# Making the feed-forward gate behind the last projection and applying it at the output

## The chip, the cores and the metric

The kernel runs on eight cores of one Trainium2 chip. Cores 0 to 3 lie on one die, cores 4 to 7 on the other. Each core works alone on one half of the tokens of one batch element; the cores exchange nothing. The metric is the device time of the slowest core, in microseconds, as a median over runs.

## The reference: one conditioned transformer block

The input x has shape (4, 512, 256) and the condition c has shape (4, 256). With LN a layer norm (eps 1e-6, weight and bias) and 16 heads of 16 channels, everything in float32:

```
ada = silu(c) @ w_ada + b_ada          # six parts of 256: shift, scale, gate; twice
sh_msa, sc_msa, g_msa, sh_mlp, sc_mlp, g_mlp = split(ada, 6)
h = LN1(x) * (1 + sc_msa) + sh_msa
qkv = (h @ w_qkv + b_qkv) * gamma_qkv
x = x + gamma1 * g_msa * gamma_attn_out * (softmax(q k^T / 4) v @ w_proj + b_proj)
h = LN2(x) * (1 + sc_mlp) + sh_mlp
mlp = gelu_tanh(h @ w_fc1 + b_fc1) @ w_fc2 + b_fc2      # 256 -> 1024 -> 256
x = x + gamma2 * g_mlp * mlp
```

The two gates, gamma1 * g_msa and gamma2 * g_mlp, are one value per channel and batch element. The second one scales the feed-forward output; it can be put into w_fc2 and b_fc2 ahead of the product, or be multiplied in behind it.

## The kernel before

**Tiling.** A core reads all 512 tokens of its batch element as four tiles X of 128 tokens by 256 channels, since keys and values need all of them; its own 256 queries are the first two tiles (QT = 2). Channels are two tiles of 128 (KT = 2), the hidden width 1024 is eight tiles (FT = 8). The heads are worked in four groups of four. Plain float32 products run in several passes; where a product is split into a high and a low part (w1_high, w1_low, w2_high, w2_low, UH and so on), float32r products of the parts, high by high, low by high and high by low, replace them.

**Stages.** Layer norm and the first part of ada; the q, k and v products; then 16 steps of attention (four groups by four key tiles). A step forms scores (L536, L538), ScalarE turns them into exponentials (L733), and TensorE multiplies by the values (L555). Beside this run the row maxima of later groups (L463, reduced by DVE in L859, split into two parts in L868 and L869, turned by TensorE in L516) and the normalisation of finished groups (L571, L876, L880). Behind the steps come the projection with the first residual (L578, L366), the second layer norm (DVE L891 to L898), its turn (L599), fc1 (L609), GELU (ScalarE L762, DVE L922 for the low part) and fc2 (L620).

**What sets the order.** Each engine has its own program; semaphores connect them. TensorE, ScalarE and DVE all walk through one list that `attention_order` writes: `PRELUDE`, then the steps, with extra work put beside a step by `BESIDE`, then a closing part that ends with the last projection and "ada". POOL and SP have straight programs of their own. SP issues all transfers: inputs first, then the rows of the third and fourth head groups, then the two output tiles (L351).

**The gates.** ("gates",) stands beside step 3. TensorE multiplies the widened silu(c) by both gate parts of w_ada at once, 2 x 256 columns into bank W (L371, two float32 products, recorded as four). ScalarE copies the 512 columns to `gates` in SBUF (L717); gate1 and gate2 are its halves. POOL, when it has split w_fc1 (L1016, L1019), makes gate1 (L1025, L1026), puts it into w_proj and b_proj and adds x (L1028 to L1033); then it makes gate2 (L1035, L1036) and gbias2 = gate2 * b_fc2 (L1038). Then, for each of eight tiles of w_fc2, it multiplies the tile by gate2 (L1042), copies the high part (L1043) and subtracts for the low part (L1044). The last of them releases `w2_split`, for which TensorE waits ahead of the fifth fc1 tile.

**From the last projection on.** TensorE makes the ada columns of the second layer norm (L360), then five 128-column products that only keep it busy (L377, WARM_NORM2), then turns the normalised tiles (L599). ScalarE computes the deviations (L661), loads the table for GELU through a one-element activation (L657), and waits for `affine`, which DVE's LAB (L782) releases; it then writes the channels of the first tile as H2H and H2 (L755) while DVE writes the second (L907). TensorE's fc1 starts when all four high parts are there. DVE makes the low parts (L913), waits for gbias2 (`bias2_ready`) and adds it to the residual, XB (L918). At the end DVE adds XB to each fc2 result (L928), and SP sends the tile.

On POOL and DVE, `link` makes an engine wait for its own instruction before the next one that reads its result.

Of the kernel before, what the change touches and what calls it, by code (L numbers as in the profile page):

```python
# [12 lines left out]
ALU = mybir.AluOpType  # L13
# [3 lines left out]
P = 128  # L17
# [9 lines left out]
G = 4  # L27
# [32 lines left out]
def attention_order():  # L60

    order = []
    issued = [0]

    def maxima(upto):
        while issued[0] < min(upto, G * QT * PAIRS):
            order.append(("max", issued[0]))  # L70
            g, i = divmod(issued[0], QT * PAIRS)
            if i == QT * PAIRS - 1:
                order.append(("max_split", g))
            issued[0] += 1

    for stage in PRELUDE:
        if isinstance(stage, int):
            maxima(issued[0] + stage)
        else:
            order.append(stage)  # L80
    for s in range(STEPS):
        g, kt = divmod(s, TT)
        order.append(("scores", s))
        maxima(min(issued[0] + (2 if s == 3 else 1), MAXIMA_BY[min(s, len(MAXIMA_BY) - 1)]))
        if s >= 2 and s % 2 == 0:
            order += [("values", s - 2), ("values", s - 1)]
        if kt == 2 and g < G - 1:
            order.append(("max_turn", g + 1))
        order.extend(BESIDE.get(s, ()))
        if kt == 0 and g >= 1:  # L90
            order.append(("o_copy", g - 1))
        if kt == 1 and g >= 1:
            order.append(("o_turn", g - 1))
            order.append(("o_norm", g - 1))
        if kt == 2 and g == G - 1:
            order.append(("a_turn", 0))
        maxima(MAXIMA_BY[min(s, len(MAXIMA_BY) - 1)])

    order += [("values", STEPS - 2), ("base", 0), ("values", STEPS - 1), ("o_copy", G - 1), ("base", 1),
              ("o_turn", G - 1), ("o_norm", G - 1), ("proj", 0), ("proj", 1), ("a_turn", 1), ("last_proj",), ("ada",)]  # L100
    return order


def project(*units):
# [4 lines left out]
PRELUDE = (*project(0), ("rows", 0), *project(1), ("rows", 1), *project(2), *project(3), 1, ("rows", 2), 1,  # L109
           ("rows", 3), *project(K_MID), *project(Q_MID), ("v", 0), ("v", 1), 2, *project(KQ_LAST), ("place",),  # L110
           ("place_rows",), ("max_turn", 0), 1)
BESIDE = {0: (("take", KQ_LAST), ("v", 2)), 1: (("v", 3),), 3: (("gates",),)}
MAXIMA_BY = (7, 8, 8, 10, 11, 12, 12, 14, 15, 16)
ORDER = attention_order()


LATE_STEP = 10

WARM_INPUTS, WARM_NORM1, WARM_NORM2 = 16, 1, 5

SAME = 64

# [21 lines left out]
def block_program(nc, x, cols, rows, w_qk, w_v, w_proj, w_fc1, w_fc2, w_ada, out):  # L144
    with ExitStack() as ctx:
        def sb(name, shape, dt=F32):
            return ctx.enter_context(nc.sbuf_tensor(name, shape, dt))
# [42 lines left out]
        OS = sb("OS", [P, 2, NQ])  # L190
        rden = sb("rden", [P, QT, GH])
        AQ, AT = sb("AQ", [P, QT, C]), sb("AT", [P, KT, NQ])
        gates = sb("gates", [P, 2, C])
        gate1, gate2 = gates[:, 0, :], gates[:, 1, :]
        gbias1, gbias2 = sb("gbias1", [P, C]), sb("gbias2", [P, C])
        wpg = sb("wpg", [P, KT, C])

# [23 lines left out]
        MAX_TURN_BANKS = [ST[0], W, W, W]  # L221
        ATT_BANKS = [(W, W), (ST[0], MX[2])]
        TURN2_BANKS = [(ST[0], ST[1]), (MX[2], O)]
        FC1_BANKS = [W, MX[3], ST[0], ST[1], MX[2], O]


# [128 lines left out]
        def _(pe):  # L355
# [62 lines left out]
            for stage, *a in ORDER:  # L418
# [61 lines left out]
                if stage == "v":  # L480
# [9 lines left out]
                        pe.wait_ge(full_ready[KQ_LAST], 1)  # L490
                        pe.wait_ge(high_ready[KQ_LAST], 1)
                    values_of(t)
                if stage == "gates":

                    pe.wait_ge(silu_ready, 2)
                    pe.wait_ge(ada_rest_in, 16)
                    pe.wait_ge(max_copied, 2)
                    of_both = wada[:, :, :].rearrange("p k (s c) -> p k s c", c=C)[:, :, G_MSA:G_MLP + 1:G_MLP - G_MSA, :]
                    products(W[:, :].rearrange("p (s c) -> p s c", s=2), lambda k: silu_wide[:, k, :],
                             lambda k: of_both[:, k, :, :]).then_inc(gate_done, 1)  # L500
                if stage == "ada":

                    for part in range(2):
# [88 lines left out]
                        pe.wait_ge(done, value)  # L592
                        projection(KT - 1, t).then_inc(projected, 1)

            keep_warm(WARM_NORM2, MX[3])
            for t in range(QT):
                pe.wait_ge(normed2, t + 1)
                for k in range(KT):
                    pe.transpose(TURN2_BANKS[t][k][:, 0:P], NRM[:, t, k * P:(k + 1) * P],  # L599
                                 ident[:, :]).then_inc(turned2, 1)  # L600
            pe.wait_ge(affine, 2)
            pe.wait_ge(w1_split, 1)
            pe.wait_ge(h2_high, KT * QT)

# [46 lines left out]
        def _(act):  # L651
# [45 lines left out]
            for stage, *a in ORDER:  # L697
                if stage == "take" or stage == "project" and a[1] == KT - 1 and a[0] != KQ_LAST:
                    u = a[0]
                    act.wait_ge(qk_done, UNIT_ORDER.index(u) + 1)  # L700
                    scaled(HIGH, u, g_high, b_high, high_ready)
                    scaled(FULL, u, g_whole, b_whole, full_ready)
                    if u == 0:
                        weights(wqk_in, wqk[:, :, HALVED * P:UNITS * P], 0)
                if stage == "place":
                    act.wait_ge(spare_ready, 1)
                    act.wait_ge(placed, 1)
                    act.activation(KP[:, PAIRS, :], PLACE_BANKS[0][:, :], ACT.Identity,
                                   bias=spare[:, 0:1]).then_inc(act_placed, 1)
                    act.wait_ge(placed, 3)  # L710
                    act.activation(QP[:, PAIRS:2 * PAIRS, :].rearrange("p s n -> p (s n)"), PLACE_BANKS[PAIRS][:, :],  # L711
                                   ACT.Copy).then_inc(act_placed, 1)
                if stage == "v":
                    copy_values(a[0])
                if stage == "gates":
                    act.wait_ge(gate_done, 1)
                    act.activation(gates[:, :, :].rearrange("p s c -> p (s c)"), W[:, :], ACT.Copy).then_inc(gate_raw, 1)  # L717
                if stage == "max_turn":
                    g = a[0]
                    act.wait_ge(max_turned, g + 1)  # L720
                    if g >= 2:
                        act.wait_ge(scored, 2 * TT * (g - 1))
                    act.activation(MR[:, g % 2, :], MAX_TURN_BANKS[g][:, 0:NQ], ACT.Copy).then_inc(max_copied, 1)
                if stage == "scores":
                    s = a[0]
                    if s == 2:
                        act.wait_ge(pair_ready, SLOTS // G * 2)
                    if s >= 4:
                        act.wait_ge(valued, s - 3)
                    for e in range(2):  # L730
                        u = 2 * s + e
                        act.wait_ge(scored, u + 1)
                        act.activation(probabilities(s)[:, PAIRS * e:PAIRS * (e + 1), :].rearrange("p j n -> p (j n)"),  # L733
                                       score_bank(u)[:, :], ACT.Exp).then_inc(exped, 1)
                if stage == "o_copy":
                    g = a[0]
                    act.wait_ge(valued, TT * (g + 1))
                    if g >= 2:
                        act.wait_ge(o_turned, g - 1)
                    act.activation(OS[:, g % 2, :], O[:, 0:NQ], ACT.Copy).then_inc(o_copied, 1)  # L740
                    if g == G - 1:
                        load_table(ACT.Sqrt)
                if stage == "a_turn":
                    k = a[0]
                    own = slice(P if k == KT - 1 else 0, NQ)
                    act.wait_ge(a_turned, QT * (k + 1))
                    act.activation(AT[:, k, own], ATT_BANKS[k][1][:, own], ACT.Identity, bias=vb[:, k:k + 1],
                                   scale=col("v_g", k)).then_inc(a_ready, 1)
            deviations(QT, 2)
            load_table(ACT.Gelu_apprx_tanh)  # L750
            act.wait_ge(affine, 2)
            for dst, done in ((H2H[:, 0, 0, :], h2_high), (H2[:, 0, :], h2_act)):
# [13 lines left out]
        def _(dve):  # L766
# [158 lines left out]
            dve.wait_ge(x1_biased, QT)  # L925
            for t in range(QT):
                dve.wait_ge(fc2_done, t + 1)
                dve.tensor_tensor(Y[:, t, :], MX[t][:, 0:C], XB[:, t, :], ALU.add).then_inc(y_ready, 1)  # L928

        @block.gpsimd  # L930
        def _(pool):
# [100 lines left out]
                pool.wait_ge(x_in[t], 16)  # L1032
                ins = pool.tensor_tensor(XB[:, t, :], X[:, t, :], gbias1[:, :], ALU.add)  # L1033
            ins.then_inc(biased, 1)
            link(pool.tensor_tensor(gate2[:, :], gate2[:, :], RW[:, ROW_AMLP, :], ALU.add))  # L1035
            link(pool.tensor_tensor(gate2[:, :], gate2[:, :], RW[:, ROW_G2, :], ALU.mult))  # L1036
            pool.wait_ge(w2_in, 16)
            pool.tensor_tensor(gbias2[:, :], gate2[:, :], RW[:, ROW_B2, :], ALU.mult).then_inc(bias2_ready, 1)  # L1038
            pool.wait_ge(rows_in_place[2], 16 * 12)
            pool.wait_ge(rows_in_place[G - 1], 16 * 12)  # L1040
            for m in range(FT):
                link(pool.tensor_tensor(w2[:, m, :], w2[:, m, :], gate2[:, :], ALU.mult))  # L1042
                link(pool.tensor_copy(w2_high[:, m, :], w2[:, m, :]))  # L1043
                ins = pool.tensor_tensor(w2_low[:, m, :], w2[:, m, :], w2_high[:, m, :].bitcast(F32), ALU.subtract)  # L1044
            ins.then_inc(w2_split, 1)

# [72 lines left out]
```

## Time and profile before

| what | value |
|---|---|
| time, median of 3 runs | 83.78 us (83.5 to 84.07) |
| the profiled execution | 84.25 us, its longest span 82.4 us (core 2) |
| spans of the cores | 81.1 to 82.4 us |
| busy: TensorE | 74.2 us (90%) |
| busy: ScalarE | 50.9 us (62%) |
| busy: POOL (GpSimd) | 50.7 us (62%) |
| busy: DVE (VectorE) | 45.5 us (55%) |
| chain of waits by engine | TensorE 68%, ScalarE 9%, DMA 7%, DVE 7%, SP's queue 3% |

Busy shares are means over the whole span. A TensorE that is 90% busy is not at its peak everywhere, since records of pipelined products overlap. The chain of waits says which work ended last at each instant; the rows quoted below show the stretches that the change touches. PE stands for TensorE and ACT for ScalarE in rows; PEclk is the granted clock as a share of 2.4 GHz. Times in rows are microseconds from the start of the core's span.

### The profile page before, as it was taken

Reading aid. Unit: us, or ns where it says so; the run is one execution under the profiler, and the core shown is the slowest. Engines: PE = TensorE matmul, PEld = TensorE weight load, DVE = VectorE, ACT = ScalarE, POOL = GpSimd, SP = SyncE. Lnnn points to the kernel's source line nnn. Section 1 sums busy time; section 2 is a strip of 40 time slices with the busy share of each in tenths; the row PEclk is TensorE's granted clock in tenths of the full one; section 3 lists DMA queues with packets and bytes.
Section 4 is the critical chain, followed back from the end, with each engine's and each line's share of the span. In section 5 each row is a group of like instructions: output and inputs, shape, how many; then the busy total and the mean of one; then the engine's idle time right before and its main releaser. Section 6 shows DMA issues by size and latency. Waiting matters only on the chain.

```text
span 82.4 us, 1677 instructions; the slowest of 8 cores (81.1 to 82.4 us)
## 1 busy us (share of the span) xinstructions
PE 74.2 (90%) x574; PEld 55.5 (67%) x574; DVE 45.5 (55%) x103; ACT 50.9 (62%) x100; POOL 50.7 (62%) x100
## 2 busy tenths in 40 slices
PE   2998799989998999999998989999998959999960
PEld 2997686638786778534464756665367939999950
DVE  0458568379596698084692986011025898266240
ACT  6053958984915597555775665798682752899000
POOL 5989990695550019999999999999999500000000
PEclk9999999999988888889999999999999999999997
DMA  0879999999999612121000000000000000000012
GB/s 21 164 184 226 262 294 310 290 326 295 312 338 249 171 55 99 64 73 63 0 4 0 0 0 8 0 0 0 0 8 0 0 0 0 0 0 0 8 51 76
DMA packets 5544, 8.14 MB, mean 99 GB/s; under 512 B 800, under 2 KB 4256, under 8 KB 5536
## 3 DMA queue, kind: packets, MB, share of 16 engines
q1 hardware_dynamic: 5536, 8.03, 33.5%
q8 instruction: 5, 0.08, 0.4%
q14 instruction: 3, 0.02, 0.1%
HBM read 6.59 MB, written 0.26 MB: 83 GB/s over the span
## 4 chain that ended last, share of the span: by engine, by line
PE 68%; ACT 9%; DMA 7%; DVE 7%; SPq 3%; issue 2%; ACTq 0%
PE O L555 10%; PE ST L536 7%; DMA wada<-in_w_ada 7%; PE MX L620 7%; PE MX L463 5%; PE ST L538 4%; PE W L445 4%; PE W L371 3%; PE MX L609 3%; PE O L407 2%; ACT FULL L733 2%; SPq L315 2%; PE W L609 2%; PE MX L366 2%; PE ST L609 2%
## 5 line engine op out<-in xcount | busy, mean ns | idle before, releaser
L859 DVE TENSOR_REDUCE nm<-MX 128x2 f32<-128x1024 f32 x16 | 19.0, 1219 | 8.8 <-PE MX L463 8.8
L536 PE MATMUL ST<-QP,KP 64*128 64x256 f32 x52 | 9.7, 333 | 0.8 <-ACT PB L733 0.4
L536 PEld LDWEIGHTS ST<-QP,KP 64*128 64x128 f32 x52 | 6.9, 192 | 4.1 <-issue 3.9
L733 ACT ACTIVATE PB<-ST 128x512 f32<-128x512 f32 x14 | 7.6, 602 | 2.2 <-PE ST L538 2.1
L1001 POOL TENSOR_TENSOR w_low<-FULL,UH 128x256 fp32r<-128x256 f32 x5 | 3.6, 747 | 8.7 <-ACT FULL L688 8.7
L538 PE MATMUL ST<-MR,select 64*128 64x256 f32 x52 | 8.6, 285 | 0.0
L377 PE MATMUL W<-ident 128*128 128x128 f32 x34 | 6.5, 374 | 1.6 <-POOL ident L943 1.6
L733 ACT ACTIVATE FULL<-ST 128x512 f32<-128x512 f32 x12 | 6.5, 595 | 2.0 <-PE ST L538 2.0
L377 PEld LDWEIGHTS W<-ident 128*128 128x128 f32 x34 | 6.3, 286 | 1.6 <-POOL ident L943 1.6
L463 PE MATMUL MX<-KP,QP 64*128 64x512 f32 x32 | 6.8, 438 | 0.6 <-ACT QP L711 0.4
L538 PEld LDWEIGHTS ST<-MR,select 64*128 64x128 f32 x52 | 6.9, 196 | 0.0
L1044 POOL TENSOR_TENSOR w_low<-w,w_high 128x256 fp32r<-128x256 f32 x8 | 5.8, 728 | 0.6
L620 PE MATMUL MX<-w_high,UH 128*128 128x256 f32 x32 | 6.2, 282 | 0.0
L876 DVE RECIPROCAL rden<-W 128x8 f32<-128x8 f32 x4 | 0.8, 202 | 9.5 <-PE W L571 9.5
L1042 POOL TENSOR_TENSOR w<-w,gates 128x256 f32<-128x256 f32 x8 | 5.9, 736 | 0.0
L1019 POOL TENSOR_TENSOR w_low<-w,w_high 128x256 fp32r<-128x256 f32 x8 | 5.6, 731 | 0.2
L922 DVE TENSOR_TENSOR UH<-U,UH 128x256 fp32r<-128x256 f32 x8 | 3.4, 425 | 3.4 <-ACT U L762 3.4
L657 ACT ACT_TABLE_LOAD x4 | 5.1, 1283 | 0.1
L620 PEld LDWEIGHTS MX<-w_high,UH 128*128 128x128 f32 x32 | 5.1, 188 | 0.0
L555 PE MATMUL O<-FULL,VA 128*32 128x256 f32 x64 | 4.7, 388 | 0.1
L463 PEld LDWEIGHTS MX<-KP,QP 64*128 64x128 f32 x32 | 3.2, 195 | 2.0 <-DVE KP L844 1.0
L620 PE MATMUL MX<-w_low,UH 128*128 128x256 f32 x16 | 4.5, 280 | 0.0
(210 smaller groups left out, 186.7 us busy)
## 6 DMA issues: line engine op xcount, KB each, us to landing
wada<-in_w_ada SPq DMA_DIRECT2D x1, 1024.0 KB, 12.0
w<-in_w_fc SPq DMA_DIRECT2D x2, 512.0 KB, 15.3
w<-in_w_fc SPq DMA_DIRECT2D x1, 1024.0 KB, 19.9
RW<-in_rows SPq DMA_DIRECT2D x1, 896.0 KB, 13.1
X<-in_x SPq DMA_DIRECT2D x4, 128.0 KB, 2.9
wada<-in_w_ada SPq DMA_DIRECT2D x2, 256.0 KB, 5.5
wqk<-in_w_qk SPq DMA_DIRECT2D x1, 512.0 KB, 7.5
KP<-UH SPq DMA_DIRECT2D x8, 64.0 KB, 3.8
```

Source lines behind the costliest of these rows:

```text
L377: pe.matmul(bank[:, 0:P], ident[:, :], ident[:, :], start=True, stop=True)
L463: mm = pe.matmul(MX[2 * (n % 2) + e], q_rows(g, e, pair, HALF_ROWS)[:, t * P:(t + 1) * P], k_rows(g, e, pair, HALF_ROWS), start=True, stop ...
L536: pe.matmul(bank, k_rows(g, e, pair, HALF_ROWS)[:, kt * P:(kt + 1) * P], q_rows(g, e, pair, HALF_ROWS), start=True, stop=False)
L538: mm = pe.matmul(bank, select[half, pair, :], MR[half, g % 2, :], start=False, stop=True)
L555: mm = pe.matmul(O[VW * j:VW * (j + 1), 0:NQ], VA[:, kt, head_of(g, e, pair), :], probabilities(s)[:, PAIRS * e + pair, :], start=(kt == 0 ...
L609: mm = pe.matmul(FC1_BANKS[m % len(FC1_BANKS)][:, 0:NQ], w[:, k, m * P:(m + 1) * P], H2H[:, 1 - by_high, k, :], start=(by_high and w is w1 ...
L620: mm = pe.matmul(MX[t][:, 0:C], UH[:, h, m, t * P:(t + 1) * P], (w2_high, w2_low)[w][:, m, :], start=(m == 0 and part == 0), stop=(m == FT ...
L733: act.activation(probabilities(s)[:, PAIRS * e:PAIRS * (e + 1), :].rearrange("p j n -> p (j n)"), score_bank(u)[:, :], ACT.Exp).then_inc(e ...
L859: dve.tensor_reduce(nm[:, g % 2, t, pair:GH:PAIRS], both, AX.X, ALU.max, negate=True).then_inc(maxed, 1)
L1019: ins = pool.tensor_tensor(w1_low[:, k, c:c + C], w1[:, k, c:c + C], w1_high[:, k, c:c + C].bitcast(F32), ALU.subtract)
L1042: link(pool.tensor_tensor(w2[:, m, :], w2[:, m, :], gate2[:, :], ALU.mult))
L1044: ins = pool.tensor_tensor(w2_low[:, m, :], w2[:, m, :], w2_high[:, m, :].bitcast(F32), ALU.subtract)
```

## The change

The product of both gates beside step 3 becomes a product of the first gate alone (256 columns). The second gate gets a product of its own, ("gate", 1), at the end of the list, behind "ada", into bank MX[3]; four of the five busy-keeping products go, and the one left writes bank O. ScalarE copies the second gate between the deviations and the load of the GELU table. TensorE waits for that copy ahead of fc1, since MX[3] is one of fc1's banks. POOL no longer multiplies w_fc2 by the gate; it splits w_fc2 at once and makes gate2 and gbias2 afterwards, when the copy is there. DVE multiplies each fc2 result by gate2 and then adds XB.

```diff
--- before.py
+++ after.py
@@ -97,7 +97,7 @@
         maxima(MAXIMA_BY[min(s, len(MAXIMA_BY) - 1)])
 
     order += [("values", STEPS - 2), ("base", 0), ("values", STEPS - 1), ("o_copy", G - 1), ("base", 1),
-              ("o_turn", G - 1), ("o_norm", G - 1), ("proj", 0), ("proj", 1), ("a_turn", 1), ("last_proj",), ("ada",)]
+              ("o_turn", G - 1), ("o_norm", G - 1), ("proj", 0), ("proj", 1), ("a_turn", 1), ("last_proj",), ("ada",), ("gate", 1)]
     return order
 
 
@@ -109,14 +109,14 @@
 PRELUDE = (*project(0), ("rows", 0), *project(1), ("rows", 1), *project(2), *project(3), 1, ("rows", 2), 1,
            ("rows", 3), *project(K_MID), *project(Q_MID), ("v", 0), ("v", 1), 2, *project(KQ_LAST), ("place",),
            ("place_rows",), ("max_turn", 0), 1)
-BESIDE = {0: (("take", KQ_LAST), ("v", 2)), 1: (("v", 3),), 3: (("gates",),)}
+BESIDE = {0: (("take", KQ_LAST), ("v", 2)), 1: (("v", 3),), 3: (("gate", 0),)}
 MAXIMA_BY = (7, 8, 8, 10, 11, 12, 12, 14, 15, 16)
 ORDER = attention_order()
 
 
 LATE_STEP = 10
 
-WARM_INPUTS, WARM_NORM1, WARM_NORM2 = 16, 1, 5
+WARM_INPUTS, WARM_NORM1, WARM_NORM2 = 16, 1, 1
 
 SAME = 64
 
@@ -190,8 +190,7 @@
         OS = sb("OS", [P, 2, NQ])
         rden = sb("rden", [P, QT, GH])
         AQ, AT = sb("AQ", [P, QT, C]), sb("AT", [P, KT, NQ])
-        gates = sb("gates", [P, 2, C])
-        gate1, gate2 = gates[:, 0, :], gates[:, 1, :]
+        gate1, gate2 = sb("gate1", [P, C]), sb("gate2", [P, C])
         gbias1, gbias2 = sb("gbias1", [P, C]), sb("gbias2", [P, C])
         wpg = sb("wpg", [P, KT, C])
 
@@ -221,6 +220,7 @@
         MAX_TURN_BANKS = [ST[0], W, W, W]
         ATT_BANKS = [(W, W), (ST[0], MX[2])]
         TURN2_BANKS = [(ST[0], ST[1]), (MX[2], O)]
+        GATE_BANKS = (W, MX[3])
         FC1_BANKS = [W, MX[3], ST[0], ST[1], MX[2], O]
 
 
@@ -490,14 +490,16 @@
                         pe.wait_ge(full_ready[KQ_LAST], 1)
                         pe.wait_ge(high_ready[KQ_LAST], 1)
                     values_of(t)
-                if stage == "gates":
-
-                    pe.wait_ge(silu_ready, 2)
-                    pe.wait_ge(ada_rest_in, 16)
-                    pe.wait_ge(max_copied, 2)
-                    of_both = wada[:, :, :].rearrange("p k (s c) -> p k s c", c=C)[:, :, G_MSA:G_MLP + 1:G_MLP - G_MSA, :]
-                    products(W[:, :].rearrange("p (s c) -> p s c", s=2), lambda k: silu_wide[:, k, :],
-                             lambda k: of_both[:, k, :, :]).then_inc(gate_done, 1)
+                if stage == "gate":
+
+                    m = a[0]
+                    if m == 0:
+                        pe.wait_ge(silu_ready, 2)
+                        pe.wait_ge(ada_rest_in, 16)
+                        pe.wait_ge(max_copied, 2)
+                    c0 = (G_MLP if m else G_MSA) * C
+                    products(GATE_BANKS[m][:, 0:C], lambda k: silu_wide[:, k, :],
+                             lambda k: wada[:, k, c0:c0 + C]).then_inc(gate_done, 1)
                 if stage == "ada":
 
                     for part in range(2):
@@ -592,13 +594,14 @@
                         pe.wait_ge(done, value)
                         projection(KT - 1, t).then_inc(projected, 1)
 
-            keep_warm(WARM_NORM2, MX[3])
+            keep_warm(WARM_NORM2, O)
             for t in range(QT):
                 pe.wait_ge(normed2, t + 1)
                 for k in range(KT):
                     pe.transpose(TURN2_BANKS[t][k][:, 0:P], NRM[:, t, k * P:(k + 1) * P],
                                  ident[:, :]).then_inc(turned2, 1)
             pe.wait_ge(affine, 2)
+            pe.wait_ge(gate_raw, 2)
             pe.wait_ge(w1_split, 1)
             pe.wait_ge(h2_high, KT * QT)
 
@@ -712,9 +715,9 @@
                                    ACT.Copy).then_inc(act_placed, 1)
                 if stage == "v":
                     copy_values(a[0])
-                if stage == "gates":
+                if stage == "gate" and a[0] == 0:
                     act.wait_ge(gate_done, 1)
-                    act.activation(gates[:, :, :].rearrange("p s c -> p (s c)"), W[:, :], ACT.Copy).then_inc(gate_raw, 1)
+                    act.activation(gate1[:, :], W[:, 0:C], ACT.Copy).then_inc(gate_raw, 1)
                 if stage == "max_turn":
                     g = a[0]
                     act.wait_ge(max_turned, g + 1)
@@ -747,6 +750,8 @@
                     act.activation(AT[:, k, own], ATT_BANKS[k][1][:, own], ACT.Identity, bias=vb[:, k:k + 1],
                                    scale=col("v_g", k)).then_inc(a_ready, 1)
             deviations(QT, 2)
+            act.wait_ge(gate_done, 2)
+            act.activation(gate2[:, :], GATE_BANKS[1][:, 0:C], ACT.Copy).then_inc(gate_raw, 1)
             load_table(ACT.Gelu_apprx_tanh)
             act.wait_ge(affine, 2)
             for dst, done in ((H2H[:, 0, 0, :], h2_high), (H2[:, 0, :], h2_act)):
@@ -925,7 +930,8 @@
             dve.wait_ge(x1_biased, QT)
             for t in range(QT):
                 dve.wait_ge(fc2_done, t + 1)
-                dve.tensor_tensor(Y[:, t, :], MX[t][:, 0:C], XB[:, t, :], ALU.add).then_inc(y_ready, 1)
+                link(dve.tensor_tensor(Y[:, t, :], MX[t][:, 0:C], gate2[:, :], ALU.mult))
+                dve.tensor_tensor(Y[:, t, :], Y[:, t, :], XB[:, t, :], ALU.add).then_inc(y_ready, 1)
 
         @block.gpsimd
         def _(pool):
@@ -1032,17 +1038,17 @@
                 pool.wait_ge(x_in[t], 16)
                 ins = pool.tensor_tensor(XB[:, t, :], X[:, t, :], gbias1[:, :], ALU.add)
             ins.then_inc(biased, 1)
-            link(pool.tensor_tensor(gate2[:, :], gate2[:, :], RW[:, ROW_AMLP, :], ALU.add))
-            link(pool.tensor_tensor(gate2[:, :], gate2[:, :], RW[:, ROW_G2, :], ALU.mult))
             pool.wait_ge(w2_in, 16)
-            pool.tensor_tensor(gbias2[:, :], gate2[:, :], RW[:, ROW_B2, :], ALU.mult).then_inc(bias2_ready, 1)
             pool.wait_ge(rows_in_place[2], 16 * 12)
             pool.wait_ge(rows_in_place[G - 1], 16 * 12)
             for m in range(FT):
-                link(pool.tensor_tensor(w2[:, m, :], w2[:, m, :], gate2[:, :], ALU.mult))
                 link(pool.tensor_copy(w2_high[:, m, :], w2[:, m, :]))
                 ins = pool.tensor_tensor(w2_low[:, m, :], w2[:, m, :], w2_high[:, m, :].bitcast(F32), ALU.subtract)
             ins.then_inc(w2_split, 1)
+            pool.wait_ge(gate_raw, 2)
+            link(pool.tensor_tensor(gate2[:, :], gate2[:, :], RW[:, ROW_AMLP, :], ALU.add))
+            link(pool.tensor_tensor(gate2[:, :], gate2[:, :], RW[:, ROW_G2, :], ALU.mult))
+            pool.tensor_tensor(gbias2[:, :], gate2[:, :], RW[:, ROW_B2, :], ALU.mult).then_inc(bias2_ready, 1)
 
 
 
```

## Rows read from the trace of the kernel before

**Rows 1.** Spans and clocks of the cores.

```profile
core 2: 82.4 us, clock 0.961
...
core 4: 81.7 us, clock 1.000
```

**Rows 2.** Chain of waits, core 2: start, duration, work.

```profile
35.55 2.27 PE W L371 x4
...
60.85 0.86 PE MX L366 x4
```

**Rows 3.** TensorE's timeline, core 2: start, duration, line, work, [idle before].

```profile
40.25 0.44 PE L463 MATMUL MX<-KP,QP 64*128 64x512 f32 x2
...
43.43 0.41 PE L516 MATMUL W<-ident,ms 128*128 128x128 f32 x2
...
62.33 1.13 PE L366 MATMUL MX<-wpg,AT 128*128 128x256 f32 x4 [0.39 <-DVE AT L885]
...
63.30 1.89 PE L360 MATMUL W<-silu_same,wada 128*128 128x64 f32 x16
...
65.03 1.33 PE L377 MATMUL MX<-ident 128*128 128x128 f32 x10
...
68.02 0.48 PE L609 MATMUL W<-H2H,w_high 128*128 128x256 f32 x2 [0.94 <-ACT H2H L755]
```

**Rows 4.** ScalarE's timeline, core 2, behind attention.

```profile
59.98 0.38 ACT L740 ACTIVATE OS<-O 128x256 f32<-128x256 f32 x1 [0.76 <-PE O L555]
...
64.59 1.28 ACT L657 ACT_TABLE_LOAD   x1
...
65.89 0.20 ACT L657 ACTIVATE warm<-ident 128x1 f32<-128x1 f32 x1
...
67.06 0.46 ACT L755 ACTIVATE H2H<-ST,LAB 128x128 fp32r<-128x128 f32 x1 [0.97 <-DVE LAB L782]
```

**Rows 5.** DVE's timeline, core 2.

```profile
35.32 2.35 DVE L859 TENSOR_REDUCE nm<-MX 128x2 f32<-128x1024 f32 x2 [2.57 <-PE MX L463]
...
42.20 0.58 DVE L869 TENSOR_TENSOR ms<-nm,ms 128x8 fp32r<-128x8 f32 x1
...
50.16 0.17 DVE L869 TENSOR_TENSOR ms<-nm,ms 128x8 fp32r<-128x8 f32 x1
...
69.35 0.75 DVE L918 TENSOR_TENSOR XB<-MX,gbias 128x256 f32<-128x256 f32 x2
...
78.74 0.42 DVE L928 TENSOR_TENSOR AQ<-MX,XB 128x256 f32<-128x256 f32 x1 [1.82 <-PE MX L620]
...
79.73 0.42 DVE L928 TENSOR_TENSOR AQ<-MX,XB 128x256 f32<-128x256 f32 x1 [0.57 <-PE MX L620]
```

**Rows 6.** POOL's timeline, core 2.

```profile
42.01 0.74 POOL L1025 TENSOR_TENSOR gates<-gates,RW 128x256 f32<-128x256 f32 x1
...
47.06 0.73 POOL L1035 TENSOR_TENSOR gates<-gates,RW 128x256 f32<-128x256 f32 x1
...
49.37 0.73 POOL L1042 TENSOR_TENSOR w<-w,gates 128x256 f32<-128x256 f32 x1
...
50.16 0.43 POOL L1043 CAST w_high<-w 128x256 fp32r<-128x256 f32 x1
...
51.36 0.73 POOL L1042 TENSOR_TENSOR w<-w,gates 128x256 f32<-128x256 f32 x1
```

**Rows 7.** Stretches of core 2: busy time by engine, then PEclk.

```profile
35.50:37.80 2.30, 2.30 (x8) 0.81 (x6) 2.17 (x2) 0.63 (x2) 2.30 (x6) 0.84 0.24 84
...
37.80:79.70 41.90, 39.62 (x375) 29.80 (x374) 20.87 (x54) 27.43 (x58) 25.63 (x40) 1.00 0.01 3
```

**Rows 8.** Chain of waits, core 4.

```profile
34.55 1.91 PE W L371 x4
...
61.30 0.71 PE MX L366 x2
...
66.36 0.80 ACT H2H L755 x2
```

## The prediction, made before the changed kernel was run

> **What bounds the kernel now.** I read the spans and clocks of the cores first. Core 2 ends last with 82.4 us at a mean granted TensorE clock of 0.961; a core of the other die, core 4, has 1.000 and 81.7 us [rows 1]. So the sum is made on core 2 and repeated on core 4. Then I read the chain of waits. From 27 to 62 us it is almost all TensorE: what TensorE issues in the attention loop is on the path, with short pieces of ScalarE's exponentials between. The gates' product is such a piece, four records and 2.27 us, and the scores of step 4 follow at once [rows 2]. After the last projection the path leaves TensorE: DVE's statistics and scales end in LAB, which releases ScalarE's first H2H at 67.06, and from 68.02 TensorE runs without a gap until DVE's last addition at 79.73 [rows 3 to 5]. Three places therefore count: the product at 35.55, what releases H2H at 67.06, and DVE's work behind the last product. The timelines of TensorE, ScalarE, DVE and POOL give the durations [rows 3 to 6].
>
> **Step 1, the gates' product is halved: -1.04 us.** Of the 512 columns of each record 256 remain. A projection is the same kind of product at 256 columns: four of its records take 0.86 us at a clock of 1.00, the 2.4 GHz level, thus 0.215 each [rows 2, 7]. Core 4 needs 1.91 us for four records of 512 at its clock of 1.00 [rows 1, 8]: 4 x 0.43 = 1.72, and 0.19 that does not depend on columns. On core 2 the stretch has a mean of 0.84, so it falls below the 2.4 GHz level for part of it [rows 7]; half of what varies is (2.27 - 0.19) / 2 = 1.04. Bounds: 0.86 at full clock, 1.14 if the whole 2.27 halves.
> Is it kept? TensorE's later maxima wait for DVE: the two reductions end at 35.32 + 2.35 = 37.67 [rows 5], and what needs the second of them is the maximum of step 5, at 40.25, then at 39.21 [rows 3]: 1.5 us of slack. No transfer is issued anew or moved past another. ScalarE's first copy gets shorter as well, but stood beside the scores, so I count nothing for it. Everything after the product moves with its releaser except POOL, which takes gate1 at 42.01 [rows 6], long after either copy, and stays at its own times.
>
> **Step 2, the second product behind the last projection: nothing on TensorE.** It comes after the ada columns (63.30 to 65.03) and takes the 0.86 us of a projection; in exchange the five warming products (ten records, 1.33 us from 65.03, less the 0.16 by which an end trails, so 1.17 and 66.20) become one of 0.23 [rows 3]. 65.03 + 0.86 + 0.23 = 66.12, and the transposes behind them start no later than now. No cost.
>
> **Step 3, ScalarE's copy of the second gate ahead of the GELU table: +0.96 us.** This is the wait that the change adds. ScalarE loads the GELU table at 64.59, as soon as the deviations are written, runs its one-element activation from 65.89 to 66.09 and is then idle for 0.97 us before H2H, which waits for LAB [rows 4]. Now the copy stands ahead of the load, and behind it are the load and all four H2H activations, for which TensorE's first feed-forward product waits. Working from the end of the ada columns' issue at 65.03: product 0.86 (65.89); until its end reaches ScalarE 0.20, for the ada columns' last record ends 0.16 after the next issue (63.30 + 1.89 against 65.03 [rows 3]) and a releaser takes some 0.04 (66.09); copy 0.38 as for OS and 0.02 to the load (66.49); load and step 1.30 (67.79); activation 0.20 and step 0.03 (68.02) [rows 4]. H2H stood at 67.06, so +0.96. On core 4 the same 5.69 us from the last projection (62.33 on core 2 [rows 3], so 61.30 + 5.69 = 66.99) stand against 66.36: +0.63 [rows 8]. Bounds: nothing, if the copy were ready when the deviations are, and +1.2 if the product needs the 0.19 of step 1 again.
> The row of the table load shows 1.28 us, and the next activation starts 1.30 after it [rows 4]. The Trainium skill (ScalarE: Activation LUTs, What ACT_TABLE_LOAD costs) puts a drain of about 1.38 us beside a load of 1.28; by that the sum would be higher by an estimated 1.4 us. The trace shows no such drain here.
> DVE's half of H2H needs LAB and not the copy. LAB may meet POOL's additions, but has until 68.02 before anything waits for it. All that follows (low parts, GELU, products) is released by H2H and moves with it.
>
> **Step 4, DVE's second operation at the output: +0.46 us.** Behind each tile's last product DVE now multiplies, waits for itself and adds. One such operation takes 0.42 [rows 5]. For the wait I take 0.04, between nothing and POOL's step between linked operations, 0.06 (49.37 + 0.73 to 50.16 [rows 6]). The first tile lies under TensorE: 78.74 + 0.88 = 79.62, before 79.73 [rows 5]. The second is fully on the path, and SP's last transfer is issued that much later. Bounds: 0.40 and 0.50.
>
> **Step 5, POOL: nothing.** A tile of w2 takes 51.36 - 49.37 = 1.99 us now and 51.36 - 50.16 = 1.20 without the multiplication [rows 6]. The three gate operations from 47.06 leave this place, so the split runs from 47.06 to 47.06 + 8 x 1.20 = 56.7; TensorE asks for it after its first 24 feed-forward products, near 71. The three gate operations (2.31 us, 47.06 to 49.37) go behind the copy: 66.5 to about 68.9. DVE asks for gbias2 at 69.35 + 0.96 = 70.3 [rows 5]: 1.4 us of cover; if the copy came later than that, each microsecond would cost one.
> POOL and DVE do meet: DVE's subtraction in a group's split takes 0.17 alone, and 0.58 where it starts at 42.20, under POOL's operation of 42.01 to 42.74, and ends just behind it [rows 5, 6]. With a POOL that is busy in other instants, relative to the rest, up to 0.5 may come or go at each of the later splits: 0 taken, 0.5 each way kept for the range. After 56.7 DVE is free of this, but ScalarE sets H2H then, so it is worth nothing.
>
> **The sum.** -1.04 + 0.96 + 0.46 = +0.38 us on core 2; the profiled execution (84.25 us, 1.85 of it around the span) would be 84.63. It stands 0.47 over the median of 83.78, so **the forecast is 83.78 + 0.38 = 84.2 us**, +0.5%. For core 4: -0.86 + 0.63 + 0.46 = +0.23. A difference under 1% (0.84 us) can hardly be told from none; the forecast is no change.
>
> **Rivals.**
> (a) The gain of step 1 is lost in attention: TensorE's stream moves 1 us against a POOL that does not, DVE's split is caught in two head groups for 0.5 us each, and TensorE waits for it. Then -1.04 falls away: +1.42, **85.2 us, slower**. It decides once the split, and the normalisation behind it, end after the turn that stands at 43.43 now [rows 3]. For it: the split of that group ends at 42.78 [rows 5], which leaves 0.65 for the normalisation. Against: it is caught there already, so only the other groups can add. 0.12.
> (b) The clock. TensorE's pause before the first feed-forward product grows from 0.94 us, ended by H2H at 68.02 [rows 3], to 1.9. The granted clock is 1.00, the 2.4 GHz level, through the pause of 0.94 [rows 7]; no pause of 1.9 stands in this stretch. If it fell to 1.2 GHz for the stretch from 68.0 to 72.5, these 4.5 us would double: 88.7. 0.05. The Trainium skill (TensorE: Matmul & The Clock Gate, Part 1) says that idleness halves the array's clock and activity restores it; the trace shows no fall here.
> (c) The table switch is longer than its row, or the copy under the square-root table needs a load of its own: 1.28 more on ScalarE, +1.66, 85.4. Against: the load of [rows 4] is followed at once by its activation. 0.05.
> (d) ScalarE's detour hides, because the copy comes early or the table is loaded ahead of it: -1.04 + 0.46 = -0.58, 83.2; with 0.5 less waiting for POOL 82.7. Against: program order. 0.08.
> (e) POOL's locks fall out kindly in one group: 0.3 less than the forecast, 83.9. 0.15.
>
> **How the numbers follow.** Forecast 0.55, and (a) to (e) as given. The range takes in (d) at its plain price and (a): 83.2 to 85.2, leaving out (b), (c), half of (a) and a little of (d), under 2 in 10. Faster by over 1% (below 82.94) is half of (d) and a rest: 0.06. Slower by over 1% (above 84.62) is (a) to (c) and 0.04 from the forecast's upper end: 0.26. Within: 0.68.
>
> **What would show it.** The gate's group near 35 us at 1.1 to 1.25 us, and step 4's scores that much earlier; on ScalarE, in the chain, TensorE's second gate product, its copy and the table load ahead of H2H, where LAB stood; two DVE operations of 0.42 at the end; POOL's split ended before 58 and its gate operations before gbias2 is asked for. The forecast is wrong if the turn at 43.43 does not move by about 1 us, if H2H is still released by LAB, if XB waits for gbias2, or if the first feed-forward products are spaced at more than 0.12.

## The result, and the profile after

The changed kernel takes **85.12 us** (median of six, 84.79 to 85.59) where the kernel before takes 83.63 in the same comparison: a ratio of 1.0187, 95% interval 1.014 to 1.0234, so 1.5 us slower. The forecast was 84.2. The time lies inside the stated range, near its upper end, but by luck: the likeliest case was not what happened. Of the 1.5 us about 0.1 is the sum of the five steps, and the rest is the clock, rival (b), to which the prediction gave 0.05.

The spans and clocks of the cores after come first.

```profile
core 1: 81.4 us, clock 1.000
...
core 5: 81.6 us, clock 1.000
core 6: 83.3 us, clock 0.980
core 7: 83.1 us, clock 0.979
```

Two cores of eight have a clock of 1.000 and spans of about 81.5 us; the other six show 0.979 or 0.980 and 82.6 to 83.3, on both dies. In the kernel before, core 2's lower clock lay ahead of 38 us [rows 1, 7]. To see where it now falls, read the granted clock by stretches: the same two stretches on core 6, which ends last, and then on core 1 (columns as in [rows 7]; the clock is the third number from the right).

```profile
65.00:67.00 2.00, 0.01 (x1) 0.02 (x1) 1.84 (x5) 1.99 (x5) 1.84 (x3) 1.00 0.00 0
...
68.00:70.50 2.50, 2.50 (x14) 2.50 (x14) 1.10 (x4) 0.00 (x0) 0.00 (x0) 0.50 0.00 0
```

```profile
65.00:67.00 2.00, 0.34 (x3) 0.37 (x4) 1.49 (x5) 1.99 (x6) 1.55 (x3) 1.00 0.00 0
...
68.00:70.50 2.50, 2.50 (x23) 2.50 (x22) 1.17 (x4) 1.42 (x4) 0.00 (x0) 1.00 0.00 0
```

On core 6 TensorE is idle from 65 to 67 us and is granted 0.50, the 1.2 GHz level, behind that: 14 products in 2.5 us. Core 1 makes 23 in the same stretch at 1.00, the 2.4 GHz level. TensorE's timeline of core 6 shows both edges.

```profile
64.74 0.27 PE L601 MATMUL O<-ident,NRM 128*128 128x128 f32 x1
67.01 0.48 PE L612 MATMUL W<-H2H,w_high 128*128 128x256 f32 x2 [2.00 <-ACT H2H L760]
...
67.56 0.40 PE L612 MATMUL MX<-H2H,w_high 128*128 128x256 f32 x2
67.80 0.54 PE L612 MATMUL MX<-H2H,w_low 128*128 128x256 f32 x2
68.14 0.63 PE L612 MATMUL ST<-H2H,w_high 128*128 128x256 f32 x2
...
70.70 0.91 PE L612 MATMUL ST<-H2H,w_high 128*128 128x256 f32 x4
71.45 0.40 PE L612 MATMUL MX<-H2H,w_high 128*128 128x256 f32 x2
```

The first feed-forward product on core 0 of the same execution:

```profile
66.81 0.74 PE L612 MATMUL W<-H2H,w_high 128*128 128x256 f32 x2 [2.00 <-ACT H2H L760]
```

The pause ahead of the first feed-forward product is 2.00 us, where it was 0.94 [rows 3]. On core 6, products of 256 columns first come every 0.12 us (67.56 to 67.80 for two), from 68.14 every 0.21 (twelve until 70.70), and from 71.45 every 0.12 again. There the clock falls about a microsecond behind the end of the pause, so the row of the first product looks healthy (0.48), and one has to look further on; core 4 of this execution is alike. On cores 0, 2, 3 and 7 the first product is slow already (0.63 to 0.75). The Trainium skill (TensorE: Matmul & The Clock Gate, Part 1) says that the array's clock is halved after idleness and given back by activity. The trace agrees: 0.50 behind the pause, 1.00 from 71.5.

The rest stands where the prediction put it. ScalarE's timeline of core 6:

```profile
64.28 0.38 ACT L754 ACTIVATE gate<-MX 128x256 f32<-128x256 f32 x1 [1.57 <-PE MX L371]
64.68 1.28 ACT L660 ACT_TABLE_LOAD   x1
65.97 0.20 ACT L660 ACTIVATE warm<-ident 128x1 f32<-128x1 f32 x1
66.08 0.44 ACT L760 ACTIVATE H2H<-ST,LAB 128x128 fp32r<-128x128 f32 x1
```

Copy, load, activation and H2H follow one another without a gap, where the load used to lie in a wait for DVE [rows 4]. The chain of waits of core 5, whose clock is 1.00 in both profiled executions, first after and then before, gives the sizes.

```profile
34.50 1.06 PE W L371 x4
...
60.27 1.13 PE MX L366 x4
...
66.83 0.71 PE W L612 x4
...
78.55 0.43 DVE AQ L933
...
79.01 0.42 DVE AQ L934
```

```profile
34.44 1.91 PE W L371 x4
...
61.13 0.71 PE MX L366 x2
...
67.12 0.71 PE W L609 x4
...
78.84 0.42 DVE AQ L928
```

| stretch of the chain | core 5 before | core 5 after | difference | core 6, difference |
|---|---|---|---|---|
| gate product to last projection | 26.69 | 25.77 | -0.92 | -0.95 |
| last projection to first feed-forward product | 5.99 | 6.56 | +0.57 | +0.58 |
| first feed-forward product to DVE's output | 11.72 | 11.72 | 0.00 | +1.49 |
| DVE's output to its end | 0.42 | 0.88 | +0.46 | +0.46 |
| sum | | | +0.11 | +1.58 |

Core 5 shows the five steps alone; core 6 has the same steps and loses 1.49 us more to half-speed products. All cores of the execution agree: from the first feed-forward product to DVE's output the six with the lower clock take 13.21 to 13.24 us, the two others 11.71 and 11.72. The time of the kernel is that of its slowest core, and in every one of the six executions at least four cores of eight had the lower clock. (Ratios are made from fast executions alone; three of the later kernels had mostly slow ones and are read core by core.)

### The profile page after: what moved, and what is told of

It reads as the page before. It is cut to its first block, busy times and chain, and to the rows that moved or that the text cites. A ratio compares the mean times of both kernels' runs of the same rounds, so it can differ in the third digit from the quotient of the medians.

```text
span 83.3 us, 1664 instructions; the slowest of 8 cores (81.4 to 83.3 us)
## 1 busy us (share of the span) xinstructions
PE 73.2 (88%) x570; PEld 55.8 (67%) x570; DVE 46.8 (56%) x105; ACT 51.2 (61%) x101; POOL 44.9 (54%) x92
## 4 chain that ended last, share of the span: by engine, by line
PE 64%; ACT 13%; DMA 7%; DVE 7%; SPq 3%; issue 2%; ACTq 0%
PE O L557 8%; DMA wada<-in_w_ada 7%; PE MX L623 7%; PE ST L538 6%; PE MX L463 4%; PE W L445 4%; PE ST L540 3%; PE MX L612 3%; PE ST L612 3%; PE MX L366 2%; ACT UH L691 2%; PE W L612 2%; ACT FULL L691 2%; PE W L360 2%; ACT FULL L736 2%
## 5 line engine op out<-in xcount | busy, mean ns | idle before, releaser
L1049 POOL TENSOR_TENSOR gate<-gate,RW 128x256 f32<-128x256 f32 x1 | 0.7, 721 | 8.7 <-ACT gate L754 8.7
L557 PE MATMUL O<-PB,VA 128*32 128x256 f32 x64 | 4.3, 385 | 0.0
```

Of the source, the lines that this page charges most:

```text
L557: mm = pe.matmul(O[VW * j:VW * (j + 1), 0:NQ], VA[:, kt, head_of(g, e, pair), :], probabilities(s)[:, PAIRS * e + pair, :], start=(kt == 0 ...
```

## The experiments

My theory was the clock: the pause makes it fall, and the fall makes the loss. The rival was that the feed-forward stage is slow for another reason (operands late, a bank not free) or that the clock hangs on the second gate's product or the missing warming products instead of the pause.

**The table load ahead of the copy** takes the detour of step 3 away.

```diff
             deviations(QT, 2)
+            load_table(ACT.Gelu_apprx_tanh)
             act.wait_ge(gate_done, 2)
             act.activation(gate2[:, :], GATE_BANKS[1][:, 0:C], ACT.Copy).then_inc(gate_raw, 1)
-            load_table(ACT.Gelu_apprx_tanh)
```

> The changed kernel with the load of the GELU table ahead of the copy of the second gate instead of behind it. Theory (clock): the stage from the first feed-forward product to the last fc2 product is 1.5 us longer after the change because TensorE's pause of 2.0 us before it lets the clock fall. With the load out of the way H2H is released by LAB, which POOL's gate addition holds until about 65.5, so H2H comes 0.65 us earlier and the pause shrinks to about 1.35 us. If that is short enough for the clock the time is 85.1 - 0.65 - 1.5 = 83.0 us and the granted clock stays 1.00; if not, 84.5. Rival (the stage is slow for another cause, such as its operands coming late): 84.5 with a stage as long as before this edit, 13.2 us.

Measured: 83.01 us, ratio to the kernel before 0.9922 (0.9899 to 0.9945). The pause is 1.45 us, and all cores of the profiled execution stand at 0.999 or 1.000; in another of the four executions one core has 0.979, and that one took 84.56. Moving one line gave back 2.1 us, of which the earlier H2H can explain 0.57 (5.05 us behind the last projection instead of 5.62). The theory's 83.0 holds, the rival's 84.5 does not. TensorE's, DVE's and POOL's timelines of its core 6 show the pause and what sets H2H now.

```profile
66.38 0.47 PE L612 MATMUL W<-H2H,w_high 128*128 128x256 f32 x2 [1.45 <-ACT H2H L760]
```

```profile
64.72 0.67 DVE L787 TENSOR_TENSOR LAB<-scaled_wb,rest 128x4 f32<-128x4 f32 x1
```

```profile
64.65 0.72 POOL L1049 TENSOR_TENSOR gate<-gate,RW 128x256 f32<-128x256 f32 x1 [8.75 <-ACT gate L755]
```

An addition of four elements per partition takes 0.67 us because it begins under POOL's addition (64.65 to 65.37) and ends just behind it. The Trainium skill (SBUF — State Buffer, Who interferes with whom) says that a DVE instruction with two inputs in SBUF contends with a POOL instruction that reads SBUF, over ports that one of them holds as an exclusive lock. The trace agrees.

**POOL later as well** lets LAB go first.

```diff
             pool.wait_ge(gate_raw, 2)
+            pool.wait_ge(affine, 2)
             link(pool.tensor_tensor(gate2[:, :], gate2[:, :], RW[:, ROW_AMLP, :], ALU.add))
```

> As the table-first kernel, and POOL begins its second-gate additions only when LAB is written. Theory (clock): LAB takes 0.17 instead of 0.67 us, H2H comes about 1.1 us earlier than in the changed kernel, TensorE's pause is about 0.9 us as in the kernel before, the clock stays at 1.00 and the stage takes 11.7 us: 85.1 - 1.1 - 1.5 = 82.5 us. gbias2 is then ready about 2.4 us behind LAB, near 67.4, about when DVE asks for it; if it is late, up to 0.3 us more on DVE, still off the path. Rival (another cause): 84.0 us.

Measured: **82.57 us**, ratio 0.988 (0.9844 to 0.9916). LAB takes 0.16, the pause is 0.95, and no core of any execution fell. Its core 5, DVE and then TensorE:

```profile
64.61 0.16 DVE L787 TENSOR_TENSOR LAB<-scaled_wb,rest 128x4 f32<-128x4 f32 x1
```

```profile
65.76 0.47 PE L612 MATMUL W<-H2H,w_high 128*128 128x256 f32 x2 [0.95 <-ACT H2H L760]
```

DVE's low parts now meet POOL's operations instead (1.31 us for two, 0.76 before). XB ends later behind H2H, off the path as expected, but the path does not go free: from the first feed-forward product to DVE's output it is 11.85 us where it was 11.72. This version is faster than both kernels.

**The pause filled, everything else left.**

```diff
                                  ident[:, :]).then_inc(turned2, 1)
+            pe.wait_ge(gate_raw, 2)
+            keep_warm(8, MX[3])
             pe.wait_ge(affine, 2)
```

> The changed kernel with eight more 128-column products behind the second layer norm's turn, into the bank of the gate that ScalarE has copied by then, so that TensorE is busy for about 1.85 of its 2.0 us of pause; H2H and everything on ScalarE, DVE and POOL stays where it was. Theory (clock): granted clock 1.00, stage 11.7 us, time 85.1 - 1.5 = 83.6 us, which is the kernel before, by -1.0 + 0.96 + 0.46. Rival (another cause than the pause): no change, 85.1 us; slower if the products run into the first feed-forward product.

Measured: 83.56 us, ratio 0.9983 (0.9959 to 1.0008). TensorE's timeline of its core 1, then the stretch behind it:

```profile
64.42 1.95 PE L377 MATMUL MX<-ident 128*128 128x128 f32 x16
66.58 0.47 PE L614 MATMUL W<-H2H,w_high 128*128 128x256 f32 x2 [0.21 <-ACT H2H L762]
```

```profile
66.60:70.60 4.00, 4.00 (x34) 4.00 (x34) 1.85 (x5) 2.14 (x7) 0.03 (x1) 1.00 0.00 0
```

H2H is as late as in the changed kernel (5.62 us behind the last projection in both), ScalarE, DVE and POOL do the same work, and TensorE even does more; yet the loss of 1.5 us is gone. This run by itself shows that the loss is the clock, and that an idle TensorE is its cause. What is left is the forecast's case: close to the kernel before.

**The pause alone, in the kernel before.** Six copies of 256 columns delay ScalarE; nothing reads them.

```diff
+        idle = sb("idle", [P, 6, C])
...
             deviations(QT, 2)
+            for i in range(6):
+                act.activation(idle[:, i, :], X[:, i % 2, :], ACT.Copy)
             load_table(ACT.Gelu_apprx_tanh)
```

> The kernel before with six copies of 256 columns on ScalarE between the deviations and the GELU table, into a scratch tile that nothing reads: H2H is late by about 1.1 us and TensorE's pause grows to about 2.1 us, with nothing else of the change made. Theory (clock): 83.6 + 1.1 + 1.5 = 86.2 us with a granted clock of half for some 3 us at the start of the feed-forward stage on some cores. Rival (the clock is not tied to the pause, but to the second gate's product or the fewer warming products): 84.7 us at a clock of 1.00.

Measured: 85.27 us, ratio 1.019 (1.0172 to 1.0209). The six copies took 1.93 us, less than I reckoned, so the pause grew to 1.4 us and not 2.1, and H2H is late by about 0.5. Still the clock fell, on three cores of eight in the profiled execution, where the stage takes 13.2 us against 11.7 on the other five. Its core 5:

```profile
67.44 0.47 PE L610 MATMUL W<-H2H,w_high 128*128 128x256 f32 x2 [1.38 <-ACT H2H L758]
```

```profile
67.40:71.40 4.00, 3.96 (x21) 3.99 (x22) 1.45 (x5) 0.90 (x3) 0.00 (x0) 0.59 0.00 0
```

With both gates in one product, five warming products and no second operation at the output, the same loss appears: 1.6 us, of which 0.5 is the delay. So neither the second product nor the missing warming products is needed for it.

**Step 1 alone.** The kernel before with half the product; the second gate is left out of the result.

```diff
-                    products(W[:, :].rearrange("p (s c) -> p s c", s=2), lambda k: silu_wide[:, k, :],
-                             lambda k: of_both[:, k, :, :]).then_inc(gate_done, 1)
+                    products(W[:, 0:C], lambda k: silu_wide[:, k, :],
+                             lambda k: wada[:, k, G_MSA * C:(G_MSA + 1) * C]).then_inc(gate_done, 1)
...
-                    act.activation(gates[:, :, :].rearrange("p s c -> p (s c)"), W[:, :], ACT.Copy).then_inc(gate_raw, 1)
+                    act.activation(gates[:, :, :], W[:, 0:C].unsqueeze(1).broadcast_to([P, 2, C]), ACT.Copy).then_inc(gate_raw, 1)
```

> The kernel before with only the first gate's 256 columns in the product beside step 3; ScalarE writes them into both halves, so the second gate's own product is left out and w_fc2 is scaled by the wrong gate. Step 1 alone: the forecast's -0.86 us at full clock, all of it kept to the end, 82.8 us. Rival (the gain is lost in the attention loop, in DVE's splits against POOL): 83.2 to 83.6 us with the turn of the third group moved by less than 0.5 us.

Measured: a median of 84.15 us and a ratio of 0.991 (0.9797 to 1.0022), which decides nothing, so I compare cores whose clock is 1.00, from the gate's product on. Core 4:

```profile
34.66 1.06 PE W L371 x4
...
60.41 0.71 PE MX L366 x2
...
78.08 0.42 DVE AQ L927
```

From the product to the last projection 25.75 us, where core 5 of the kernel before has 26.69, so -0.94 (core 4 itself had 26.75, so -1.00); to DVE's output 43.42 against 44.40, so -0.98. The gain is 0.85 for the columns plus about 0.1, and all of it reaches DVE's output. The two lowest executions, 82.78 and 82.89 us, lie 0.8 under the two lowest of the kernel before on that chip, 83.62 and 83.72. Rival (a) of the prediction is out.

**Step 4 alone.** The table-first kernel with POOL later, without the multiplication by gate2 at the output.

```diff
-                link(dve.tensor_tensor(Y[:, t, :], MX[t][:, 0:C], gate2[:, :], ALU.mult))
-                dve.tensor_tensor(Y[:, t, :], Y[:, t, :], XB[:, t, :], ALU.add).then_inc(y_ready, 1)
+                dve.tensor_tensor(Y[:, t, :], MX[t][:, 0:C], XB[:, t, :], ALU.add).then_inc(y_ready, 1)
```

> The table-first kernel with POOL later, without DVE's multiplication by the second gate at the output (the gate is left out of the result). Step 4 alone: the span ends 0.46 us earlier, 82.57 - 0.46 = 82.1 us. Rival (the tail is set by SP's two transfers, which lie behind one another): less than 0.2 us earlier.

Measured: a median of 84.97 us, and no ratio. DVE's timeline of core 3, without the multiplication and then with it:

```profile
77.68 0.42 DVE L933 TENSOR_TENSOR AQ<-MX,XB 128x256 f32<-128x256 f32 x1 [0.57 <-PE MX L623]
```

```profile
77.59 0.42 DVE L933 TENSOR_TENSOR AQ<-MX,gate 128x256 f32<-128x256 f32 x1
78.05 0.43 DVE L934 TENSOR_TENSOR AQ<-AQ,XB 128x256 f32<-128x256 f32 x1
```

DVE's part is 0.42 against 0.89 us. From its end (78.10 and 78.48) to the end of the span (80.3 and 80.6) there are 2.2 and 2.1 us, so the transfer follows DVE. Spans are given to 0.1 us; the median of a die's cores is 80.1 without the multiplication and 80.5 with it, so the 0.46 counts in full or nearly so.

**More pause, in steps.** The fastest version with three and with five copies on ScalarE ahead of H2H, as in the kernel with the pause alone.

```diff
+        idle = sb("idle", [P, 3, C])                            # 5 in the second kernel
...
             act.activation(gate2[:, :], GATE_BANKS[1][:, 0:C], ACT.Copy).then_inc(gate_raw, 1)
+            for i in range(3):                                  # 5 in the second kernel
+                act.activation(idle[:, i, :], X[:, i % 2, :], ACT.Copy)
```

> The table-first kernel with POOL later, and three copies of 256 columns into an unread scratch tile on ScalarE behind the second gate's copy, so that H2H is about 0.6 us later and TensorE's pause is about 1.55 us. Theory (the pause alone decides, and chance decides on each core): the clock falls on some cores or none; 83.2 us if on none, 84.7 if on one or more. Rival (in the table-first kernels TensorE's work ahead of the pause protects the clock): 83.2 us, clock 1.00 on all cores in all executions.

> As before with five copies, so a pause of about 2.2 us. Theory: the clock falls on half of the cores or more, 82.6 + 1.3 + 1.5 = 85.4 us. Rival: 83.9 us at a clock of 1.00.

Measured: 83.25 us with three (ratio 0.9964, 0.9933 to 0.9995), pause 1.40; 86.11 with five, without a ratio, pause 2.01; the lowest execution took 84.70 us. In the profiled execution the cores without a fall end at 81.3 to 82.0 us and the two on which only this stage fell, 0 and 4, at 82.6. Core 4 with five copies:

```profile
66.41 0.77 PE L613 MATMUL W<-H2H,w_high 128*128 128x256 f32 x2 [2.01 <-ACT H2H L763]
```

Here too the first product is slow already. Counting the cores whose mean clock was 0.981 or less, over all executions:

| kernel | pause, us | cores with the lower clock |
|---|---|---|
| changed, pause filled | 0.21 | 0 of 48 |
| table first, POOL later | 0.95 | 0 of 32 |
| the same, three copies | 1.40 | 2 of 80 |
| table first | 1.45 | 1 of 32 |
| before, six copies | 1.38 to 1.43 | 11 of 32 |
| changed | 2.00 | 29 of 48 |
| table first, POOL later, five copies | 2.01 | 23 of 40 |

The mean clock doesn't say where a core fell. In the traced executions it can be seen: of the five copies' 23 at least one, core 5, did not fall in this stage but near 13.5 us, behind an earlier pause.

```profile
12.35 1.29 PE L396 MATMUL MX<-ident,NRM 128*128 128x128 f32 x8 [1.99 <-DVE NRM L821]
```

```profile
13.80:16.80 3.00, 2.95 (x8) 1.89 (x7) 2.34 (x5) 1.84 (x5) 0.00 (x0) 0.50 0.94 306
70.00:74.00 4.00, 3.99 (x33) 4.00 (x34) 1.85 (x5) 2.14 (x7) 0.43 (x1) 1.00 0.00 0
```

The half product and the single operation are not in the table for this reason. Their pause in this stage is 0.95 us, and by the same count they have 4 of 80 and 7 of 32 cores; but none of their sixteen traced cores fell here, and the two of them with the lower clock (core 2 and core 0) fell between 12.0 and 12.8 us, in or right behind pauses of 1.85 and 1.60 us in which TensorE waited for the first layer norm. So another stage, with other work around it, has falls beside pauses of this length too; there also not on every core, as core 3 of the half product kept 1.00 through one of 1.83.

From 0.95 to 2.0 us the fall goes from never to about half of the cores or more, and which cores it is changes from one execution to the next. What stays open is the row in the middle: at 1.4 us the kernel before fell some ten times as often (11 of 32) as the table-first kernels (3 of 112). Something besides the length of the pause counts there, and no run here settles what.

## Why the prediction was right or wrong

- **Step 1 (-1.04 on core 2, -0.86 on core 4): right.** Measured -0.92 and -0.95 on cores at full clock, -0.94 alone. The 0.1 beyond the columns comes from DVE's splits: in the changed kernel the third group's subtraction still takes 0.66 us on core 6, under POOL, and its turn gains only 0.7, but the last group's takes 0.17 (0.66 before) and the turn behind it has gained 1.0. That was the +-0.5 of step 5, at its mild end.
- **Step 2 (nothing on TensorE): right.** The product takes 0.92 us in the chain, and the turn is not late.
- **Step 3 (+0.96 and +0.63): right, but it stopped too early.** From the last projection to H2H the prediction worked out 5.69 us; core 6 has 5.62 (60.46 to 66.08). The release is copy, load and activation in sequence, as written, and no drain shows behind the load.
- **Step 4 (+0.46): right**, 0.46 in the changed kernel and 0.47 alone.
- **Step 5 (nothing): right.** The split ended at about 56.0 us, gbias2 at 67.06, and DVE used it from 68.35. LAB was caught by POOL for 0.5 us, as said, under ScalarE's detour.
- **The sum: the step that failed is rival (b).** The prediction saw the pause grow to 1.9 us (measured 2.00), said what would follow if the clock fell, and gave it 0.05; in the sum it put the clock at nothing, so that the stage behind the pause kept its length, where it measured 13.2 us instead of 11.7 on six cores of eight. Its evidence was a pause of 0.94 without a fall [rows 3, 7], which says nothing of a pause twice as long; a chance near one half was the honest figure for something never seen in the trace. With eight cores it should have been higher still, since one fallen core sets the time. The price was mis-sized the other way: 4.5 us for a stage at half speed throughout, where the fall covers some 3 us and costs 1.5. That the time is inside the range all the same is luck: its upper end, 85.2, was made for (a), which did not happen, and (b) at its price of 88.7 had been left out. One of the prediction's own signs of being wrong came up: the first feed-forward products are spaced at 0.21 us and not 0.12.
- **Rivals (a), (c), (d), (e):** (a) is out by the half product; (c) by the load's rows; (d) is what the table-first kernel made of it, and there the time was 83.0 to its 83.2; (e) happened within step 1.

## What to carry to other kernels

A wait that is put on an engine off the path can cost more than its length: ask how long TensorE stands idle behind it, and when that pause grows, put a fall of the clock into the sum with a chance of its own, for the slowest of all cores; here a growth from 0.95 to 1.4 us was already enough in one kernel. Ahead of a wait, put what doesn't depend on it: the table load moved up by two lines turned +1.9% into -0.8%, and one more wait on POOL, so that a small DVE addition goes first, into -1.2%. A few products on data that nobody needs hold the clock where the wait can't be shortened.

## What the runs showed of the hardware that I had not expected

The clock can fall when the pause is already over: about 1 us behind its end on core 6 of the changed kernel (first product at 67.01, half speed from 68.14), while on core 0 and, with five copies, on core 4 the first product was slow (0.74 and 0.77 us for 0.48). It came back after about 3 us. Cores of one die with the same program and the same pause of 2.00 us differ, 29 of 48 with a fall; and a pause of 1.4 us was nearly harmless in one order of work (2 of 80) and not in another (11 of 32).
